# Layer norms beside the graph attention: the inverse root as exp(-0.5 ln(var + eps))

## What was changed

In the three message stages the norm's standard deviation (Sqrt with a bias of eps on ScalarE, then a reciprocal on VectorE) becomes two ScalarE instructions: Ln with the same bias, and Exp with a scale of -0.5, which waits for the logarithm. The reciprocals and their waits go from VectorE. At its start each message stage loads on ScalarE the table set that is named for both functions.

```diff
         elif name == "scale":
-            dve.wait_ge(self.s_std, n)
-            nc.vector.reciprocal(self.rstd[:, :], self.std[:, :]).then_inc(self.s_rstd, 1)
             dve.wait_ge(self.s_rstd, n)
...
         if name == "root":
             act.wait_ge(self.s_mv, n)
-            nc.scalar.activation(self.std[:, :], self.mv[:, :, 1], ACT.Sqrt, bias=keep["eps"][:, 0:1]).then_inc(self.s_std, 1)
+            nc.scalar.activation(self.std[:, :], self.mv[:, :, 1], ACT.Ln, bias=keep["eps"][:, 0:1]).then_inc(self.s_std, 1)
+            act.wait_ge(self.s_std, n)
+            nc.scalar.activation(self.rstd[:, :], self.std[:, :], ACT.Exp, scale=-0.5).then_inc(self.s_rstd, 1)
...
-    def invert(self, dve, j, n):
-        dve.wait_ge(self.s_std[j], n)
-        self.nc.vector.reciprocal(self.rstd[j][:, :], self.std[j][:, :]).then_inc(self.s_rstd[j], 1)
...
                 act.wait_ge(self.s_mv[j], n)
-                nc.scalar.activation(self.std[j][:, :], self.mv[j][:, :, 1], ACT.Sqrt, bias=self.keep["eps"][:, 0:1]).then_inc(self.s_std[j], 1)
+                nc.scalar.activation(self.std[j][:, :], self.mv[j][:, :, 1], ACT.Ln, bias=self.keep["eps"][:, 0:1]).then_inc(self.s_std[j], 1)
+                act.wait_ge(self.s_std[j], n)
+                nc.scalar.activation(self.rstd[j][:, :], self.std[j][:, :], ACT.Exp, scale=-0.5).then_inc(self.s_rstd[j], 1)
...
+                nc.scalar.preload_act_table_set("natural_log_exp_and_others")
                 act.wait_ge(s_zero, 1)
                 nc.scalar.copy(acc[:, :, :], zeros.unsqueeze(1).to_broadcast([P, N_TILES, GAT_SUM])).then_inc(s_zero, 1)
```

More of the change, by code:

```diff
@@ L1486, in dve @@
             elif name == "scale0":
-                self.invert(dve, 0, n)
                 dve.wait_ge(self.s_rstd[0], n)
@@ L1527, in dve @@
             elif name == "finish1":
-                self.invert(dve, 1, n)
                 self.finish(dve, 1, n, self.y1, self.rows["ln1_b"]).then_inc(self.s_y1, 1)
@@ L1540, in dve @@
             elif name == "finish2":
-                self.invert(dve, 2, n)
                 self.finish(dve, 2, n, self.y2, self.rows["ln2_b"]).then_inc(self.s_y2a, 1)
```

## The program it belongs to

```python
def gat_conv(x, src, dst, w, a_src, a_dst, bias):
    ...
    e = leaky_relu(s[src] + d[dst], negative_slope=0.2)
    m = segment_max(e, dst, num_segments=N)
    ex = jnp.exp(e - m[dst])
    alpha = ex / (segment_sum(ex, dst, num_segments=N)[dst] + 1e-16)
    return segment_sum(h[src] * alpha[:, :, None], dst, num_segments=N).reshape(N, H * HD) + bias
...
def _layernorm(x, g, b):
    mu = jnp.mean(x, axis=-1, keepdims=True)
    var = jnp.mean((x - mu) ** 2, axis=-1, keepdims=True)
    return (x - mu) * jax.lax.rsqrt(var + LN_EPS) * g + b
def _phi(x):
    return jnp.where(x > 0, x + 1.0, jnp.exp(x))
```

## The kernel as it stood

| what | value |
|---|---|
| median of 3 runs | 6779.75 us (6777.49 to 6796.99) |
| span of the profiled execution | 6780.5 us |
| busy share of the span: PE, DVE, ACT, POOL | 78%, 71%, 61%, 52% |
| busy from 1800 to 2400 us (second message stage): PE, DVE, ACT, POOL | 509.5, 440.8, 546.3, 452.8 us of 600 |
| granted TensorE clock from 1800 to 2400 us | 0.95 |
| ACT table loads on L2040, L1591 and L1306 together | 155, of 1283 ns each |
| roots on L1306 and L1591 | 25 and 75 |

### Its profile

One profiled execution on the slowest core, in us unless ns is written; L12 is line 12 of the kernel. 1 busy time (PEld: TensorE's weight loads), 2 busy tenths in 40 slices (PEclk: granted clock), 3 DMA queues, 4 the chain that ended last, 5 costly groups with the idle time before them and its releaser, 6 DMA issues. The chain is left out here.

```text
span 6780.5 us, 97974 instructions
## 1 busy us (share of the span) xinstructions
PE 5312.3 (78%) x22256; PEld 3745.4 (55%) x22256; DVE 4782.2 (71%) x13168; ACT 4129.4 (61%) x13347; POOL 3520.4 (52%) x3571
## 2 busy tenths in 40 slices
PE   1768888855788888458888878999988877777798
PEld 1634444434455555345555547888884566565446
DVE  5756666676677777847777777878872587777793
ACT  4568888875798999749999974444436322111142
POOL 3377777716777776177777740000000577777501
PEclk8878888876899999769999998999999998888899
DMA  6354544435444444354444425555557534333402
GB/s 184 116 150 136 142 138 137 132 100 158 123 123 123 125 125 114 120 143 122 123 127 124 123 79 189 187 181 187 199 194 260 183 115 126 110 110 101 122 0 77
DMA packets 511973, 920.50 MB, mean 136 GB/s; under 512 B 89659, under 2 KB 345612, under 8 KB 511436
## 3 DMA queue, kind: packets, MB, share of 16 engines
q0 software_dynamic: 166320, 446.82, 24.2%
q1 hardware_dynamic: 345259, 469.88, 21.3%
HBM read 773.29 MB, written 152.30 MB: 137 GB/s over the span
## 5 line engine op out<-in xcount | busy, mean ns | idle before, releaser
L1831 POOL DMA_INDIRECT gm_got<-scratch_feat,keep_src_tab x2490 | 2383.1, 957 | 802.8 <-issue 651.1
L2053 ACT ACTIVATE gm_got<-gm_got 128x64 f32<-128x64 f32 x9804 | 2387.4, 336 | 6.1 <-DVE gm_got L1967 5.1
L2108 PE MATMUL gm_bank<-gm_got,gm_onehot 128*128 128x264 f32 x4980 | 1786.4, 457 | 496.4 <-DVE gat_acc L1991 290.9
L2108 PEld LDWEIGHTS gm_bank<-gm_got,gm_onehot 128*128 128x128 f32 x4980 | 884.4, 210 | 1111.3 <-ACT gm_got L2053 698.2
L1991 DVE TENSOR_TENSOR gat_acc<-gat_acc,gm_bank 128x264 f32 x2490 | 1056.5, 424 | 498.4 <-PE gm_bank L2108 226.7
L1114 POOL DMA_INDIRECT mix1a_got<-scratch_rel_feat,layer_rel_tab x240 | 241.3, 1005 | 1370.8 <-issue 1369.3
L1114 POOL DMA_INDIRECT mix1b_got<-scratch_rel_feat,layer_rel_tab x590 | 585.9, 993 | 189.6 <-issue 185.6
L1998 DVE TENSOR_TENSOR gm_onehot<-gm_iota,keep_dst_tab 128x640 f32<-128x640 f32 x498 | 405.4, 814 | 193.0 <-PE gm_bank L2108 190.6
L1171 PE MATMUL mix1b_m_bank<-mix1b_got,mix1b_onehot 128*128 128x256 f32 x1180 | 381.1, 459 | 155.5 <-DVE logit_acc L1145 110.7
L837 POOL DMA_INDIRECT scratch_first<-gat_scores,keep_first_pos x150 | 216.3, 1442 | 490.4 <-DVE gat_scores L820 448.9
L1171 PEld LDWEIGHTS mix1b_m_bank<-mix1b_got,mix1b_onehot 128*128 128x128 f32 x1180 | 242.6, 224 | 261.3 <-DVE mix1b_onehot L1123 151.8
(11 more groups left out here) (581 smaller groups left out, 9687.0 us busy)
## 6 DMA issues: line engine op xcount, KB each, us to landing
moe_w<-scratch_ffn_cut SPq DMA_DIRECT2D x312, 512.0 KB, 3.3
scratch_rel_feat<-rel_out SPq DMA_DIRECT2D x50, 1024.0 KB, 6.0
gm_got<-scratch_feat,keep_src_tab POOLq DMA_INDIRECT x2490, 2.8
gm_flags<-scratch_flags SPq DMA_DIRECT2D x84, 300.0 KB
scratch_feat<-gf_row SPq DMA_DIRECT2D x50, 260.0 KB, 3.8
gm_x<-scratch_x SPq DMA_DIRECT2D x50, 256.0 KB
gf_feat<-scratch_feat SPq DMA_DIRECT2D x50, 256.0 KB, 4.2
gf_old<-scratch_hidden SPq DMA_DIRECT2D x50, 256.0 KB, 4.9
```

What stands on the lines that cost most here:

```text
L1831: nc.gpsimd.indirect_dma_start(out=got[:, place // GROUPS, place % GROUPS * GROUP + j, 0:GAT_ROW], out_offset=None, in_=dram["feat"][layer ...
L2053: last = nc.scalar.activation(rows, rows, ACT.Copy, scale=got[:, b, i, D + h:D + h + 1])
L2108: nc.tensor.matmul(bank[i % BANKS][:, 0:GAT_SUM], onehot[:, i % HOTS, :], got[:, v[1] % B, i, :], start=True, stop=True).then_inc(s_sum, 1)
```

## Expected

The prediction took GpSimd's gather issue to bound the message stages, with ScalarE close behind. Real waiting of 30 us and 12 us of tails made a 42 us gain, to 6738 us, range 6705 to 6770.

## On the chip

The edit saved 0.51% of the run time.

The kernel after takes 6751.59 us (median of 6, 6742.31 to 6755.43), the kernel before on the same chip 6782.66 us: ratio 0.9949, 95% interval 0.9934 to 0.9963, 31 us faster. On another chip, where it ran again, the ratio was 0.9959 (0.9943 to 0.9974), 6753.93 against 6779.25 us, 25 us faster. The profiled execution took 6749.72 us with a span of 6747.9 us.

A forecast was written before the change was run, and what follows sets the result against it.

The forecast's parts named there:

- 30 us of waiting: Message stages: GpSimd's real waiting for the sums comes back, 23, 5 and 2 us in the three layers, 30 us.
- 12 us of tails: Message stages, last gather to last sum (55 to 67 us): sums following the gathers more closely save 12 us in all.
- The gathers bind: Message stages: GpSimd issues a gather about every 1.25 us, 830 in some 1037 us a layer, hiding most of ScalarE's relief.
- What the loads weigh on ScalarE: Message stages: 199 us of loads go, 100 exponentials and waits add perhaps 40 us; ScalarE is relieved of some 155 us.
- The counter-case of the forecast: Norms: separate logarithm and exponential sets add about one 1.283 us load each; about 6880 us; slower by over 0.3%: 0.08.
- The term that was missing: Message stages' norms: the forecast said 100 reciprocals leave VectorE, but gave that no size.

## Review

### Why the prediction was right in time and only in part about the cause

The time forecast, 6738 us in 6705 to 6770, was 14 us low: a gain of 42 us against 31 (25 on the other chip). In the message stages, all that the forecast priced, its 42 us stand against 22.6 (24.0 in the second profile of the kernel after): its two terms, 30 us of waiting and 12 us of tails, came out at 20.8 and 1.8. The nearness in time is in part luck.

**The main cause.** The change took two things out of the message stages, 100 reciprocals from VectorE and 152 table loads from ScalarE; the gain is the sum of both, and most of what the loads cost is hidden, by GpSimd's gather queue and by ScalarE's waits for other engines. With the reciprocals alone taken out, all table loads left, the kernel took 6761.8 against 6777.9 us, 16 us less (11 to 24 by the 95% interval). With the table loads alone taken out, the reciprocals left, it took 6769.7 against 6779.3 us, about 10 less (3 to 20), and with both out 6753.9, 25 us less on that chip. Which part is the larger these intervals do not settle, and three other runs without the loads gained less (6769.6 and 6770.0 against 6775.2 us, and 6785.6 against 6779.4, where the place of the code cost time). What the queue hides is seen with every fifth gather left out: there the whole change was worth 83 us (6748.3 to 6665.6), and the loads about 50 of them. That is still far from the 195 us that the loads took: ahead of the softmax's two exponentials ScalarE then waited 72 us longer for VectorE than in the kernel before with the same gathers left out (138.8 and 87.3 us against 87.7 and 66.9).

**The gathers bind: right, but narrowly.** The forecast said that 830 gathers can't be issued faster than in some 1037 us, and that most of what ScalarE is relieved of lies beside them. From first gather to last the stages now take 1051.4, 1047.5 and 1045.8 us, and of 183.8 us less work on ScalarE 25 to 31 came back. But in the kernel before the engines were close behind the queue: with a fifth of its gathers left out it fell by only 31 us in all, where 154 gathers of 1.25 us would by estimate have allowed some 190 a stage. And with the queue out of the way 83 us came back and not 184, so the queue is a part of the reason and not the whole. In the first stage the engines set the pace, as the forecast had it by its 23 us of waiting for the sums: with a fifth of the gathers left out it still took 1058.3 us from first gather to last, against 1068.5.

**What the loads weigh on ScalarE: right in kind, low in size.** 155 us of relief were forecast and 183.8 measured. Of the loads three were left, so 195 us went, and the added exponentials cost 20.3 us and 3.2 us of waiting where 40 had been allowed. The Trainium skill, "ScalarE: Activation LUTs", section "Table sets: the hidden batching unit", has logarithm and exponential together in one set and square root and exponential in two; the trace agrees, with 3 loads after and 155 before. The counter-case of the forecast, separate sets with some 6880 us, did not come about.

**The waiting that comes back: almost half too large.** 23, 5 and 2 us were forecast for the three stages, and the gathers' spans fell by 17.1, 2.7 and 1.0 (19.4, 4.7 and -1.2 in the second profile). That nearly all of it lies in the first stage was right.

**The step that failed: the tails.** The forecast took 12 us from the time between the last gather and the last sum, because the sums would follow the gathers more closely. They fell by 1.8 us in all (1.1 in the second profile). Here is the first part of the softmax in the window before the last of the second stage (start, duration, operation), before and after:

```profile
2676.45 0.28 DVE L1920 TENSOR_TENSOR gm_e<-gm_got,gm_d_edge 128x120 f32<-128x120 f32 x1
```

```profile
2656.38 0.28 DVE L1915 TENSOR_TENSOR gm_e<-gm_got,gm_d_edge 128x120 f32<-128x120 f32 x1 [0.83 <-DMA gm_got<-scratch_feat,keep_src_tab]
```

After the change it waits 0.83 us for that window's last gather, and from there on the engines still have more than a whole window to go: 87.2 us to the last sum, 88.3 before. In this stage, then, that stretch hardly depended on how close the sums were, and over the three stages the 12 us were 10 too many.

**The term that was missing: the reciprocals.** The forecast named them and gave them no price. Taken out by themselves they were worth 16 us; a reciprocal of two columns takes 0.13 to 0.17 us, and it held VectorE for 0.18 to 0.26, 21.5 us in all. They are no term to add to the 30 us of waiting: in the first stage the queue's waits for the sums fell from 67.0 to 43.4 us with the reciprocals alone out and to 37.1 with the loads alone out (33.9 in a second profile). The forecast put these waits down to ScalarE alone. In the first stage, where it had 23 us of them, the loads alone did bring 15 to 17 us (8 and 12 in two other kernels without them); in the second the reciprocals alone brought 6 us and the loads 2 or 3.

**What stays open.** Loads taken out alone, with Relu and Copy for logarithm and exponential and the reciprocals on VectorE, made the second and third stage together about 5 us longer than before (2225.4 and 2226.7 against 2221.0). With the reciprocals gone these two fell below the kernel before, whether the loads stayed (2215.4) or went too (2215.7 and 2216.5). Why the loads' going brought nothing there was not found. TensorE was busy 10 to 11 us longer there for the same matmuls, but in one of the two profiles of the kernel after, whose stages were shorter, it was 6 us longer too. Nor can the 10 us by which the two spans differ outside the message stages be put down to the change: the mixture of experts, with the same code, takes 940 to 958 us in eleven profiles.

### What to carry to other kernels

Before pricing the relief of a busy engine, take the rhythm of the queue that feeds it, busy time and issue together (here about 1.26 us a gather; the page has GpSimd 52% busy over the whole span, but in these stages the queue is nearly continuous): only its real waits came back. Price every instruction that a change takes from an engine in the loop, the tiny ones too, by the time between its neighbours and not by its own duration. And test each half of a change alone on the same chip; here the half that had been given no price was worth about as much as the other.

### What the runs showed of the hardware that had not been expected

A loop's time can depend on where its code lies. With the table loads gone by a Relu for the square root and ScalarE's loop of the third stage at one place, 111 instruction packets were fetched in the stage, ScalarE stood twelve times for about 1.2 us without an event, and first to last gather took 1065.4 us; with the loop 16 instructions further on it was 61 packets, no such waits and 1052.1 us (one profile each). The Trainium skill, "Runtime: NRT & Kernel Launch", section "Instruction fetch mechanics", says that a taken branch to code outside a window of two pages has to wait for a fetch of it; the packets and the waits agree with that. It need not cost anything: the kernel before fetches 111 packets in its second stage, with 0.7 us of such waits ahead of the scaling.

A change of table set costs 1283 ns in the trace and nothing to speak of beside it. ScalarE's timeline in the kernel before (start, duration, operation) has the load right behind a scaling and the root right behind the load, and all idle time ahead of the 155 loads is 2.7 us:

```profile
2636.72 1.05 ACT L2053 ACTIVATE gm_got<-gm_got 128x64 f32<-128x64 f32 x4
2637.80 1.28 ACT L1591 ACT_TABLE_LOAD   x1
2639.09 0.29 ACT L1591 ACTIVATE gm_std<-gm_mv,keep_eps 128x2 f32<-128x2 f32 x1
```

The Trainium skill, "ScalarE: Activation LUTs", section "What ACT_TABLE_LOAD costs", has the same 1283 ns and about 1380 ns of draining beside it; the drain is not seen here, and the measurement decides.
